# An eight-core pre-norm decoder kernel: one period per item in the layers, values projected ahead, key blocks mixed on 32-row tiles, quads scored in pairs

## Chip, cores and metric

The kernel runs on the 8 NeuronCores of one Trainium2 chip. Each core takes 2 of the 16 sequences and runs the same program; nothing passes between cores. The metric is the device time in microseconds of the slowest core.

## The reference

The state x has 16 sequences of 256 tokens with 128 channels, all in float32. Three stages follow each other:

```python
x = x + self_attention(layernorm(x))          # 16 heads of 8, causal
x = x + cross_and_self(layernorm(x), ctx)     # 16 heads of 8, ctx of 64 tokens
x = x + transformer(layernorm(x))             # 6 layers, below
for i in range(6):
    x = attn_layer(shift_tokens(x), Wqkv[i], ...) + x    # 16 heads of 64
    x = ffn_layer(shift_tokens(x), ...) + x              # LN, 341 hidden, gated by GELU
```

In a layer's attention queries and keys are normalised to length 1, scaled and rotated (rotary with a scale by position). Tokens lie in 8 windows of 32, and a query sees the keys of its own window and of the one before: `sim = q @ k * 8`, masked, softmax over 64 keys, times the values, and then `Wo`. `shift_tokens` moves half of the channels by one token.

## The kernel before, in words

`attention_blocks` (from line 235) runs the first two stages. A unit is two heads of one sequence (self-attention) or four (cross-attention): 16 units in the first block, 24 in the second, of which 8 are cross units. TensorE scores a unit (lines 650 to 672), adds the causal mask by a matmul with the identity, VectorE takes maxima (571 to 582), ScalarE exponentials (455), TensorE turns the probabilities (695, 699), ScalarE or VectorE copies them, and TensorE mixes the values (703 to 728). Every head is scored over all 128 rows, from queries that are zero outside the head's channels. Between the blocks TensorE multiplies each head's value and output weights of layer 0 (`multiply_weights`, line 199), and ScalarE takes the products into `w_vo` (line 212).

`transformer_layers` (from line 803) runs 12 items, item n being layer n // 2 of sequence n % 2. All queues are written out by hand; an engine runs its list in order and waits for semaphores. For one item:
- `project` (1281): queries and keys of 16 heads, 8 steps of 512 columns. Each product is split into three fp32r matmuls (high by high, low by high, high by low parts). ScalarE squares (1000), VectorE multiplies by two tables (1150, 1151), GpSimd adds the halves (927) and rotates (937), TensorE sums squares over a head (1308), ScalarE takes logarithm and exponential for the inverse norm (1010, 1012), VectorE lays the results down in `k_t` and `q_t` (1161).
- `scores` (1333) for each of 4 quads (4 heads): two masks by matmul, then 64 matmuls (8 windows, 2 halves of the head, 4 heads) on four 32-by-32 tiles. An fp32 matmul is two passes, each with a weight load and a matmul instruction of its own, so a quad has 128 such pairs. VectorE takes negative maxima (1172), TensorE adds them by a matmul (`shift`, 1359), ScalarE takes the exponential (1035), VectorE sums and inverts (1178, 1183), GpSimd normalises (944), TensorE turns (1375), ScalarE copies (1042).
- `mix` (1379): windows of the token state itself, turned by TensorE (`turn_windows`, 1311) into `xw`, are mixed by the probabilities, into 16 heads by 128 channels; `attend` (1393) then applies the products of value and output weights of 16 heads, 32 passes of 256 columns. No values are projected.
- The feed-forward part: mean and variance by matmul, `hidden` (1406) in three blocks of two matmuls, GELU on ScalarE (1058) between two loads of its function table (1084, 1088), gate on VectorE (1238), output matmuls (1458).

TensorE's list for period `it` starts with the scores of item `it`, with the feed-forward part of item `it - 1` between them; then come the projections of item `it + 1` and the mix and attend of item `it`. Item 0 is projected ahead of the loop. Once a layer one transfer of 2632 KB brings the next weights into `raw` (SP, line 905), after everything that reads `raw` is done; ScalarE rounds them (177), GpSimd makes the low parts (183) and the tables (193, 194).

## Time and profile before

| | |
|---|---|
| median of 3 runs | 811.86 us (810.96 to 812.64) |
| the profiled execution | 811.91 us |
| its slowest core (5), first to last instruction | 810.0 us |
| TensorE matmul busy / weight load busy | 700.4 us (86%) / 537.8 us (66%) |
| VectorE / ScalarE / GpSimd busy | 453.4 / 377.8 / 322.0 us |
| first instruction of the six layers (VectorE, L1129) | at 184.0 us |
| TensorE's granted clock, mean of the core | 0.953 of full |
| instruction queue | 76 packets, 1.25 MB |

The profile is of one execution. PE is TensorE's matmuls, PEld its weight loads, DVE VectorE, ACT ScalarE, POOL GpSimd, SP the engine that issues transfers. Matmuls are pipelined: a record's duration holds the latency, so spacing of starts, not duration, tells the rate. In the rows below "L" is the line, `out<-in` are the tensors (t_ shared, f_ of the layers, a_ of attention), and a bracket gives the idle time ahead of an instruction and what ended it; "issue" means that nothing in the profile was waited for. The cores' spans lie between 798.5 and 810.0 us.

### The profile page before, as it was taken

How to read it: one execution, taken by the hardware profiler on the slowest of the kernel's cores; microseconds unless marked ns; L12 is line 12 of the kernel's file. 1: busy time of each engine (PE TensorE's matmuls, PEld its weight loads, DVE VectorE, ACT ScalarE, POOL GpSimd, SP SyncE). 2: the span in 40 equal slices, each digit the busy share in tenths (PEclk: the TensorE clock that was granted, in tenths of full speed). 3: DMA queues.
4: the chain of work that ended last, by engine and by line, in shares of the span. 5: the costliest groups of instructions: out<-in, count | busy, mean ns of one | idle time of the engine just before them, and what ended most of it. 6: DMA issues, size and time to landing. Idle time of an engine off the chain costs nothing. (4 is left out here: it accounts for less than half of the span.)

```text
span 810.0 us, 22262 instructions; the slowest of 8 cores (798.5 to 810.0 us)
## 1 busy us (share of the span) xinstructions
PE 700.4 (86%) x9570; PEld 537.8 (66%) x9570; DVE 453.4 (56%) x888; ACT 377.8 (47%) x711; POOL 322.0 (40%) x314
## 2 busy tenths in 40 slices
PE   4998899967799888998979979798798998988876
PEld 2776577755667667676667857677567776776644
DVE  4554454436484674937648375573755738566312
ACT  4554654534263544735347443573535735264411
POOL 3202000006385651856428563384624836244100
PEclk9997799987899999999999999999999999999958
DMA  7000000003000300003000030000300000000000
GB/s 229 2 1 1 1 1 2 1 1 133 4 1 3 133 3 3 0 4 135 2 2 2 3 134 2 3 1 4 134 2 2 2 3 1 2 3 1 4 0 14
DMA packets 3458, 19.83 MB, mean 24 GB/s; under 512 B 672, under 2 KB 2336, under 8 KB 2592
## 3 DMA queue, kind: packets, MB, share of 16 engines
q1 hardware_dynamic: 3360, 18.41, 6.4%
q8 instruction: 76, 1.25, 0.7%
q14 instruction: 22, 0.18, 0.1%
HBM read 18.14 MB, written 0.26 MB: 23 GB/s over the span
## 5 line engine op out<-in xcount | busy, mean ns | idle before, releaser
L944 POOL TENSOR_TENSOR f_prob<-f_prob,f_rden 128x512 f32<-128x512 f32 x48 | 51.8, 1079 | 238.7 <-DVE f_rden L1183 238.6
L937 POOL TENSOR_TENSOR f_rot<-f_up,f_vp 128x512 f32<-128x512 f32 x96 | 133.3, 1393 | 25.0 <-DVE t_k_t L1161 24.3
L927 POOL TENSOR_TENSOR f_sqs<-f_sq 128x256 f32<-128x256 f32 x96 | 69.2, 734 | 126.7 <-ACT f_sq L1000 126.7
L1353 PE MATMUL f_pscore<-t_k_t,t_q_t 32*32 32x64 f32 x6144 | 103.3, 217 | 12.8 <-issue 12.7
L1353 PEld LDWEIGHTS f_pscore<-t_k_t,t_q_t 32*32 32x32 f32 x6144 | 92.0, 106 | 26.7 <-issue 26.7
L1402 PE MATMUL f_plast<-f_y_t,t_w_vo 128*128 128x256 f32 x384 | 88.2, 389 | 1.5 <-ACT f_y_t L1049 0.8
L1308 PE MATMUL f_plast<-f_sqs,t_head_ones 128*128 128x256 f32 x192 | 66.9, 438 | 24.3 <-POOL f_sqs L927 22.7
L1402 PEld LDWEIGHTS f_plast<-f_y_t,t_w_vo 128*128 128x128 f32 x384 | 74.0, 195 | 14.4 <-ACT f_y_t L1049 2.4
L1294 PE MATMUL f_pqk<-f_xs_hi,t_wqk_hi 128*128 128x256 f32 x192 | 65.4, 341 | 20.8 <-issue 20.8
L1150 DVE TENSOR_TENSOR f_up<-f_pqk,t_straight 128x512 f32<-128x512 f32 x96 | 65.6, 684 | 30.2 <-POOL f_rot L937 14.3
L1000 ACT ACTIVATE f_sq<-f_pqk 128x512 f32<-128x512 f32 x96 | 54.6, 592 | 36.0 <-PE f_pqk L1296 35.0
L1172 DVE TENSOR_REDUCE f_negmax<-f_pscore 128x8 fp32r<-128x512 f32 x48 | 33.1, 690 | 65.1 <-PE f_pscore L1353 64.8
L1035 ACT ACTIVATE f_prob<-f_pscore 128x512 f32<-128x512 f32 x48 | 28.6, 596 | 80.1 <-PE f_pscore L1362 80.1
L1308 PEld LDWEIGHTS f_plast<-f_sqs,t_head_ones 128*128 128x128 f32 x192 | 30.5, 198 | 52.8 <-POOL f_sqs L927 51.8
L1151 DVE TENSOR_TENSOR f_vp<-f_pqk,t_crossed 128x512 f32<-128x512 f32 x96 | 65.3, 680 | 0.0
L1387 PE MATMUL f_pscore<-f_prob_t,t_xw 64*128 64x512 f32 (+2 forms) x240 | 60.8, 582 | 1.6 <-ACT f_y_t L1049 1.6
L1294 PEld LDWEIGHTS f_pqk<-f_xs_hi,t_wqk_hi 128*128 128x128 f32 x192 | 38.3, 200 | 27.0 <-issue 23.5
L1295 PE MATMUL f_pqk<-f_xs_lo,t_wqk_hi 128*128 128x256 f32 x192 | 56.1, 292 | 0.0
L1296 PE MATMUL f_pqk<-f_xs_hi,t_wqk_lo 128*128 128x256 f32 x192 | 56.0, 292 | 0.0
L1075 ACT ACTIVATE f_y_t<-f_y_t 128x256 f32<-128x256 f32 x12 | 5.0, 416 | 106.2 <-DVE f_y_t L1225 106.2
L1161 DVE SCALAR_TENSOR_TENSOR t_k_t<-f_rn,f_rot 128x512 f32<-128x512 f32 x48 | 52.0, 1084 | 1.5 <-ACT f_rn L1012 1.5
L1010 ACT ACTIVATE f_rn<-f_plast 128x512 f32<-128x512 f32 x48 | 28.7, 597 | 47.2 <-PE f_plast L1308 47.2
(188 smaller groups left out, 1374.5 us busy)
## 6 DMA issues: line engine op xcount, KB each, us to landing
t_raw<-w_layers SPq DMA_DIRECT2D x6, 2632.0 KB, 10.0
a_w<-w_attn SPq DMA_DIRECT2D x1, 772.0 KB, 6.6
t_trig<-consts SPq DMA_DIRECT2D x1, 512.0 KB, 8.5
a_x<-x SPq DMA_DIRECT2D x1, 256.0 KB, 2.8
out<-stream SPq DMA_DIRECT2D x1, 256.0 KB, 2.3
t_ident<-consts SPq DMA_DIRECT2D x1, 64.0 KB, 2.5
a_causal<-consts SPq DMA_DIRECT2D x1, 64.0 KB, 3.4
a_ctx_t<-ctx_t SPq DMA_DIRECT2D x2, 32.0 KB, 6.5
```

The source lines that it names most:

```text
L927: nc.gpsimd.tensor_tensor(out=sqs[:, m % 2], in0=sq[:, m % 2, 0], in1=sq[:, m % 2, 1], op=ALU.add)\
L937: nc.gpsimd.tensor_tensor(out=rot[:, k % 3], in0=up[:, m % 2], in1=vp[:, m % 2, ::-1, :], op=ALU.add).then_inc(rotated, 1)
L1000: nc.scalar.activation(sq[:, m % 2].rearrange("p a n -> p (a n)"), p_qk[:, m % 2, :], ACT.Square)\
L1150: nc.vector.tensor_tensor(out=up[:, m % 2], in0=src, in1=straight[:, slot, t], op=ALU.mult)
L1151: nc.vector.tensor_tensor(out=vp[:, m % 2], in0=src, in1=crossed[:, slot, t], op=ALU.mult).then_inc(scaled, 1)
L1294: nc.tensor.matmul(out, hi, xs_hi[:, n % 2, :], start=True, stop=False)
L1295: nc.tensor.matmul(out, hi, xs_lo[:, n % 2, :], start=False, stop=False)
L1296: last = nc.tensor.matmul(out, lo, xs_hi[:, n % 2, :], start=False, stop=True)
L1308: nc.tensor.matmul(p_norm[:, t * T:(t + 1) * T], head_ones[:], sqs[:, m % 2, :], start=True, stop=True)\
L1353: last = nc.tensor.matmul(out[r, KEYS * w:KEYS * (w + 1)], q_t[r, j, ab, WINDOW * w:WINDOW * (w + 1)], k_t[r, j, ab, WINDOW * w:WINDOW * w ...
L1387: last = nc.tensor.matmul(p_score[:, odd, at_j * P:to_j * P].rearrange("p (j n) -> p j n", n=P), xw[r, p, :], prob_t[r, at_j:to_j, p, :], ...
L1402: last = nc.tensor.matmul(p_att, w_vo[:, layer_of(it) % 2, 8 * (head % 2) + head // 2, :], y_t[:, head, :], start=(head == 0), stop=(head ...
```

## The change

In the attention stage heads 2d and 2d + 1 of a unit are replaced by two heads in neighbouring 32-row groups of the queries and keys, each scored on its own 32 rows (`q_m[rows[n], ...]` by `k_m[rows[n], ...]`); outputs are laid out to match, and the rows of the output weights are reordered on the host. The keys are set by one ScalarE operation in place of four operations, and only half of the query tiles are made ahead of the first unit. The weight products and `w_vo` are gone.

In the layers the values are projected (`values`, four matmuls of 512 columns from the token state by `Wv`) and copied by ScalarE. `mix` runs per pair of quads: 64 matmuls with 32 rows (one block of keys) and 64 output columns, 32 or 64 moving columns wide, in four turns that each wait for the one before on TensorE itself. `attend` is 8 matmuls an item. `scores` takes two quads at once: quad q of a pair writes its own bank, with heads shifted by q column groups, so eight tiles are named in a row. Maxima, exponentials, sums and normalising run over 1024 columns; the maxima are subtracted on VectorE in PSUM in place of TensorE's `shift`. Projections are multiplied by both tables in one VectorE instruction, inverse norms stay in PSUM, and `sqs` and `rot` have four buffers. Queries, keys and values of item t, and mix, attend and feed-forward of item t - 1 run in one period t. The weights come in two transfers, `raw_qk` and a double-buffered `rest`; biases of a layer are summed at its own start.

A shortened diff; ScalarE's and GpSimd's new lists are left out. On ScalarE, after `square(t, 6)`, come the square of the centred state, in every second period the rounding of the next weights, `invert_deviation`, `invert_norms(t, 2)`, `exponentials(t, 0)`, `square(t, 7)`, the table load, three GELUs, the table load back, `invert_norms(t, 3)` and `copy_turned(t, 0)`. GpSimd makes the next tables at the end of every second period.

```diff
-    wv = wqkv[:, :, 2 * INNER:].reshape(DEPTH, DIM, 8, P)
-    w[:, :, W_V[0]:W_V[1]] = wv.transpose(0, 3, 2, 1).reshape(DEPTH, P, INNER)
-    wo = np.asarray(inp["L0_ffn_Wo"]).reshape(DEPTH, 8, P, DIM)
+    w[:, :, W_V[0]:W_V[1]] = wqkv[:, :, 2 * INNER:]
+    heads = [4 * (2 * u + q) + (2 * half + c - q) % 4
+             for u in range(QUADS // 2) for half in range(2) for q in range(2) for c in range(2)]
+    wo = np.asarray(inp["L0_ffn_Wo"]).reshape(DEPTH, HEADS, DIM_HEAD, DIM)[:, heads].reshape(DEPTH, 8, P, DIM)
     w[:, :, W_O[0]:W_O[1]] = wo.transpose(0, 2, 1, 3).reshape(DEPTH, P, INNER)
...
-        self.raw = sb("raw", [P, W_COLS])
+        self.raw_qk = sb("raw_qk", [P, 2 * INNER])
+        self.rest = sb("rest", [P, 2, W_COLS - W_REST])
...
                     for n in range(2):
-                        h = 2 * d + n
-                        q, k = q_m[:, h % 4, at_s:at_s + T], k_tiles[h // 4][:, at_s:at_s + T]
-                        nc.tensor.matmul(s[:, n, 0:P], q[:, 0:P], k[:, 0:P], start=True, stop=True)
-                        nc.tensor.matmul(s[:, n, P:384], q[:, P:T], k, start=False,
-                                         stop=True, skip_group_check=True)
+                        nc.tensor.matmul(s[:, n, 0:P], q_m[rows[n], r, at_s:at_s + P], k_m[rows[n], at_s:at_s + P],
+                                         start=True, stop=True)
+                    for n in range(2):
+                        nc.tensor.matmul(s[:, n, P:384], q_m[rows[n], r, at_s + P:at_s + T], k_m[rows[n], at_s:at_s + T],
+                                         start=False, stop=True, skip_group_check=True)
+                    for n in range(2):
...
-                    pe.wait_ge(t_layer.w_in, 16)
-                    for q in range(4):
-                        multiply_weights(nc, t_layer, q, bank[q // 2][:, q % 2, :])
-                else:
-                    sum_bias(nc, t_layer, p_out[:, 0, :])
+                if blk:
+                    pe.wait_ge(t_layer.rest_in, 16)
+                    sum_bias(nc, t_layer, 0, p_out[:, 0, :])
...
+                sp.wait_ge(hi_made, layer)
                 sp.wait_ge(lo_made, 2 * layer)
-                sp.wait_ge(tables_set, 2 * layer)
-                sp.wait_ge(vo_sum, 4 * layer)
-                sp.wait_ge(b1_sum, layer)
-                sp.wait_ge(b1_set, layer)
-                sp.dma_start(raw[:], w_layers[layer]).then_inc(w_in, 16)
+                sp.dma_start(tiles.raw_qk[:], w_layers[layer][:, 0:W_REST]).then_inc(qk_in, 16)
+                if layer >= 2:
+                    sp.wait_ge(out_set, SEQS * (layer - 1))
+                sp.dma_start(rest[:, layer % 2, :], w_layers[layer][:, W_REST:W_COLS]).then_inc(rest_in, 16)
...
+            def highest(n, u):
+                if is_item(n):
+                    k = PAIRS * n + u
+                    dve.wait_ge(scored, k + 1)
+                    s4 = all_windows(p_score[:])
+                    nc.vector.tensor_reduce(highs[:, u], s4, AX.X, ALU.max).then_inc(maxed, 1)
+                    dve.wait_ge(maxed, k + 1)
+                    nc.vector.tensor_tensor(out=s4, in0=s4, in1=highs[:, u].unsqueeze(3).broadcast_to(s4.shape),
+                                            op=ALU.subtract).then_inc(lowered, 1)
...
+                    src = p_qk[:, m % 2, :].unsqueeze(1).broadcast_to([P, 2, 2 * T])
+                    nc.vector.tensor_tensor(out=turns[:, k % 2].rearrange("p c a n -> p c (a n)"), in0=src,
+                                            in1=tables[:, slot, of].rearrange("p c a n -> p c (a n)"), op=ALU.mult)\
+                        .then_inc(scaled, 1)
...
+            def values(n, c):
+                if is_item(n):
+                    if c == 0:
+                        pe.wait_ge(shifted_in, n + 1)
+                        pe.wait_ge(rest_in, 16 * (layer_of(n) + 1))
+                        if n:
+                            pe.wait_ge(exped, PAIRS * n)
+                    else:
+                        pe.wait_ge(v_set, 4 * n + 2)
+                    wv = columns(layer_of(n), W_V)
+                    for half in range(2):
+                        nc.tensor.matmul(p_score[:, half, :], xs[:, n % SEQS, c * P:(c + 1) * P],
+                                         wv[:, 512 * half:512 * half + 512], start=True, stop=True).then_inc(v_sum, 1)
+            def scores(n, u):
+                if is_item(n):
+                    pe.wait_ge(laid, PROJ * n + 4 * (u + 1))
+                    if u:
+                        pe.wait_ge(exped, PAIRS * n + 1)
+                    else:
+                        pe.wait_ge(v_set, 4 * (n + 1))
+                    for q in range(2):
+                        nc.tensor.matmul(p_score[:, q, :], ident_b[:], mask[:], start=True, stop=True)
+                    for w in range(WINDOWS):
+                        for ab in range(2):
+                            for q in range(2):
+                                for i in range(4):
+                                    r = slice(32 * i, 32 * i + 32)
+                                    to = 32 * ((i + q) % 4)
+                                    last = nc.tensor.matmul(by_block(p_score[to:to + 32, q, :])[:, w],
+                                                            q_t[r, 2 * u + q, ab, WINDOW * w:WINDOW * (w + 1)],
+                                                            k_t[r, 2 * u + q, ab, WINDOW * w:WINDOW * w + KEYS],
+                                                            start=False, stop=True, skip_group_check=True)
+                    last.then_inc(scored, 1)
...
+            def mix(n, u):
+                if is_item(n):
+                    k = PAIRS * n + u
+                    pe.wait_ge(turned_out, 2 * (k + 1))
+                    if u == 0:
+                        pe.wait_ge(v_set, 4 * (n + 1))
+                    for turn in range(4):
+                        if turn:
+                            pe.wait_ge(mix_row, 3 * k + turn)
+                        for tile in range(TOKEN_TILES):
+                            for q in range(2):
+                                for half in range(2):
+                                    row = (turn + half) % 4
+                                    block = 4 * tile + row
+                                    windows = 2 if block + 1 < WINDOWS else 1
+                                    r = slice(32 * row, 32 * row + 32)
+                                    for c in range(2):
+                                        g = 2 * half + c
+                                        head = 4 * (2 * u + q) + (g - q) % 4
+                                        cols = slice(q * T + WINDOW * block, q * T + WINDOW * (block + windows))
+                                        last = nc.tensor.matmul(
+                                            p_mix[64 * c:64 * c + 64, half, cols].rearrange("p (b n) -> p b n", n=WINDOW),
+                                            v[r, n % SEQS, tile, DIM_HEAD * head:DIM_HEAD * (head + 1)],
+                                            prob_t[r, u, q, 2 * tile:2 * tile + windows, WINDOW * g:WINDOW * (g + 1)],
+                                            start=turn == 0 and tile == 0 and q == 0, stop=True, skip_group_check=True)
+                        last.then_inc(mixed if turn == 3 else mix_row, 1)
+            def attend(n, u):
+                if is_item(n):
+                    pe.wait_ge(mixed_a, PAIRS * n + u + 1)
+                    pe.wait_ge(mixed_v, PAIRS * n + u + 1)
+                    if u == 0 and n:
+                        pe.wait_ge(out_set, n)
+                    wo = columns(layer_of(n), W_O).rearrange("p (c n) -> p c n", n=P)
+                    for half in range(2):
+                        for q in range(2):
+                            last = nc.tensor.matmul(p_sum, wo[:, 4 * u + 2 * half + q, :], y_t[:, u, half, q, :],
+                                                    start=u == 0 and half == 0 and q == 0,
+                                                    stop=u == PAIRS - 1 and half == 1 and q == 1)
+                    last.then_inc(attended, 1)
...
+            for t in range(ITEMS + 1):
+                split_inputs(t)
+                highest(t - 1, 1)
+                scale(t, 0)
+                copy_mix(t - 1, 0)
+                denominators(t - 1, 1)
+                if prepares_ffn(t):
+                    dve.wait_ge(rest_in, 16 * (layer_of(t) + 1))
+                    take_ffn_weights(nc, dve, tiles, layer_of(t), p_out)
+                scale(t, 1)
+                scale(t, 2)
+                lay(t, 0)
+                lay(t, 1)
+                scale(t, 3)
+                copy_mix(t - 1, 1)
+                scale(t, 4)
+                add_attention(t - 1)
+                lay(t, 2)
+                lay(t, 3)
+                centre(t - 1)
+                scale(t, 5)
+                scale(t, 6)
+                highest(t, 0)
+                divide_deviation(t - 1)
+                lay(t, 4)
+                denominators(t, 0)
+                gate_hidden(t - 1, 0)
+                lay(t, 5)
+                gate_hidden(t - 1, 1)
+                scale(t, 7)
+                gate_hidden(t - 1, 2)
+                lay(t, 6)
+                lay(t, 7)
+                add_ffn(t - 1)
...
+            for t in range(ITEMS + 1):
+                project(t, 0)
+                project(t, 1)
+                mix(t - 1, 0)
+                if prepares_ffn(t):
+                    sum_next_bias(layer_of(t))
+                values(t, 0)
+                project(t, 2)
+                sum_squares(t, 0)
+                if prepares_ffn(t):
+                    pe.wait_ge(b1_set, layer_of(t) + 1)
+                attend(t - 1, 0)
+                turn_probs(t - 1, 1)
+                project(t, 3)
+                project(t, 4)
+                mix(t - 1, 1)
+                sum_squares(t, 1)
+                attend(t - 1, 1)
+                values(t, 1)
+                average(t - 1)
+                project(t, 5)
+                project(t, 6)
+                scores(t, 0)
+                variance(t - 1)
+                sum_squares(t, 2)
+                project(t, 7)
+                for m in range(3):
+                    hidden(t - 1, m)
+                sum_squares(t, 3)
+                turn_probs(t, 0)
+                feed_out(t - 1)
+                scores(t, 1)
```

## Rows read from the trace of the kernel before

**Rows 1.** VectorE line 1220: how often it ran, first and last start.

```profile
L1220 DVE TENSOR_TENSOR f_y_t<-f_plast,t_x x12: 425/425/425, 253.9 to 794.1; 128x256 f32<-128x256 f32 x12
```

**Rows 2.** Busy us of the engines, 246 to 794 us; then clock, DMA.

```profile
246.00:794.00 548.00, 483.09 (x7696) 376.43 (x7694) 317.18 (x569) 255.29 (x454) 267.36 (x254) 0.97 0.06 22
```

**Rows 3.** TensorE in time (start, us, idle before); last the page's queue.

```profile
306.42 1.59 PEld L1353 LDWEIGHTS f_pscore<-t_k_t,t_q_t 32*32 32x32 f32 x109 [0.58 <-issue]
...
309.68 0.26 PEld L1353 LDWEIGHTS f_pscore<-t_k_t,t_q_t 32*32 32x32 f32 x14 [0.21 <-issue]
...
310.15 1.70 PEld L1353 LDWEIGHTS f_pscore<-t_k_t,t_q_t 32*32 32x32 f32 x114 [0.22 <-issue]
...
317.68 0.15 PEld L1353 LDWEIGHTS f_pscore<-t_k_t,t_q_t 32*32 32x32 f32 x7 [0.33 <-issue]
...
510.69 0.82 PE L1353 MATMUL f_pscore<-t_k_t,t_q_t 32*32 32x64 f32 x42 [1.82 <-issue]
...
q8 instruction: 76, 1.25, 0.7%
```

**Rows 4.** TensorE's matmuls in one self-attention unit, in order of time.

```profile
100.62 0.63 PE L726 MATMUL a_ps<-a_prob_t,a_v_a 128*32 128x256 f32 x4
...
101.40 0.49 PE L668 MATMUL a_ps<-t_straight,t_w_vo 128*128 128x128 f32 x2
...
103.04 0.82 PE L699 MATMUL a_ps<-t_ident,a_prob 128*128 128x128 f32 x6
...
103.79 0.63 PE L726 MATMUL a_ps<-a_prob_t,a_v_a 128*32 128x256 f32 x4
```

**Rows 5.** Groups by line, attend and mix: busy us, mean ns, idle.

```profile
L1402 PE MATMUL f_plast<-f_y_t,t_w_vo 128*128 128x256 f32 x384 | 88.2, 389 | 1.5 <-ACT f_y_t L1049 0.8
...
L1387 PE MATMUL f_pscore<-f_prob_t,t_xw 64*128 64x512 f32 (+2 forms) x240 | 60.8, 582 | 1.6 <-ACT f_y_t L1049 1.6
```

**Rows 6.** Mixing of a cross unit, TensorE in order of time.

```profile
124.14 1.07 PE L716 MATMUL a_ps<-a_prob_t,a_vc_a 128*32 128x128 f32 x16
```

**Rows 7.** Between the two attention blocks, in order of time.

```profile
79.25 1.12 DVE L506 TENSOR_SCALAR a_xn<-a_x_mid,a_moments,a_rstd 128x128 f32<-128x128 f32 x4
...
82.88 1.12 PE L623 MATMUL a_ps<-t_ident,a_xn 128*128 128x128 f32 x4
```

**Rows 8.** Half a projection, TensorE in order of time.

```profile
323.07 0.28 PE L1294 MATMUL f_pqk<-f_xs_hi,t_wqk_hi 128*128 128x256 f32 x1
...
323.42 0.28 PE L1294 MATMUL f_pqk<-f_xs_hi,t_wqk_hi 128*128 128x256 f32 x1
```

**Rows 9.** Scoring, line 1353: ns min/median/max, first and last start.

```profile
L1353 PE MATMUL f_pscore<-t_k_t,t_q_t x6144: 211/214/312, 207.3 to 764.4; 32*32 32x64 f32 x199
```

**Rows 10.** Groups by line for durations: busy us, mean ns, idle.

```profile
L1161 DVE SCALAR_TENSOR_TENSOR t_k_t<-f_rn,f_rot 128x512 f32<-128x512 f32 x48 | 52.0, 1084 | 1.5 <-ACT f_rn L1012 1.5
...
L944 POOL TENSOR_TENSOR f_prob<-f_prob,f_rden 128x512 f32<-128x512 f32 x48 | 51.8, 1079 | 238.7 <-DVE f_rden L1183 238.6
...
L1161 DVE SCALAR_TENSOR_TENSOR t_q_t<-f_rn,f_rot 128x512 f32<-128x512 f32 x48 | 33.1, 689 | 0.0
...
L1084 ACT ACT_TABLE_LOAD x12 | 15.4, 1283 | 0.2
...
L177 ACT CAST t_wqk_hi<-t_raw 128x2048 fp32r<-128x2048 f32 x6 | 11.4, 1899 | 0.1
...
L1058 ACT ACTIVATE f_y_t<-f_pqk,t_b 128x256 f32<-128x256 f32 x24 | 10.1, 472 | 1.8 <-PE f_pqk L1413 1.8
...
L536 DVE COPY a_o_t<-a_ps 128x1024 f32<-128x1024 f32 x4 | 4.9, 1222 | 7.2 <-PE a_ps L716 4.3 <-PE a_ps L728 2.8
```

**Rows 11.** An exponential and the sum behind it, in order of time.

```profile
308.63 0.60 ACT L1035 ACTIVATE f_prob<-f_pscore 128x512 f32<-128x512 f32 x1 [2.38 <-PE f_pscore L1362]
...
309.26 0.69 DVE L1178 TENSOR_REDUCE f_den<-f_prob 128x8 f32<-128x512 f32 x1 [0.34 <-ACT f_prob L1035]
```

**Rows 12.** Busy us of the engines, 771.8 to 788.9 us; then clock.

```profile
771.80:788.90 17.10, 14.65 (x35) 7.92 (x35) 2.77 (x4) 2.93 (x5) 0.00 (x0) 0.50 0.00 0
```

More of the change, by code:

```diff
@@ L858, in transformer_layers @@
[L858 to L867 removed]
+        sqs = sb("sqs", [P, 4, T])
```

1018 lines of the change are left out of this document (416 added, 602 removed).

## The prediction

> **What bounds the kernel now.** I read the windows of the stages first, then one instruction that runs once an item, then TensorE's weight loads in order of time with the idle time put down to "issue", last the groups by line for durations. The six layers begin at 184 us of core 5's span of 810.0 us. The profiled execution took 811.91, so 1.9 us lie around the span; the median of the runs, 811.86, is the same, and the sum is made against the profiled execution. The layers run 12 items (6 layers x 2 sequences). The sum behind the attend (VectorE, L1220) starts first at 253.9 and last at 794.1 [rows 1]: 540.2 / 11 = 49.1 us an item. From 246 to 794 us TensorE is busy 88% of the time and the next engine, VectorE, 58% [rows 2]. So an item ends when TensorE's queue ends, or when something that this queue waits for in order does.
>
> The item holds one more limit. Scoring a quad is 128 pairs of weight load and matmul, and 109 of them issue in 1.59 us, 14.6 ns a pair, on four row tiles. But it breaks off: pairs resume at 306.42 and at 310.15 behind "issue" gaps, and again at 317.68 [rows 3]. From 306.42 to 310.15 the queue issues 109 + 14 pairs of scores, one shift, two variance passes and two masks, (109 + 14 + 1 + 2 + 2) x 2 = 256 instructions, in 3.73 us. The next 7.53 us hold 508 and a few waits. The instruction queue moves 1.25 MB in 76 packets [rows 3], 16.4 KB each, and 9570 loads and as many matmuls by 76 are 252 a packet. I read: TensorE's instructions come in blocks of 256, and one is usable 3.7 us after the last was begun. TensorE now outruns that only inside the quads. Beside a weight transfer one gap is 1.82 us [rows 3].
>
> **Attention stage.** A self-attention unit now repeats after 3.17 us, and TensorE's starts leave no rest: mixing 0.78, scores 1.64, transposes 0.75 [rows 4]. The change scores both heads of a unit at once, in different 32-row tiles. Of a head's 0.82 us the matmuls (384 columns in two passes, at 0.23 for 256 [rows 5]) are 0.69, the mask 0.13. Two at once are 0.69 + 0.26, and 0.2 for changes of tile, since going to 32-row tiles shows a gap of 0.21 [rows 3]: 1.15, a unit 2.68, 0.49 less. Times 30 intervals: 15 us; bounds 0 (no overlap, or the softmax chain takes over) and 19. The eight cross units spread their outputs over four column groups where two alternate now. Two overlap already: 16 passes of 128 columns take 1.07 us, six full-width ones 0.82 [rows 6, 4]. I take 0.3 each, 2.4. The weight products between the blocks (L207) go: the normalised tokens were ready at 80.37 but turned at 82.88 [rows 7], 2.5. One key operation in place of four: 1.1. Sum 21 us; the layers start at 163.
>
> **An item in the layers**, laid out along TensorE's queue.
> *First half, up to the first scores.* Seven projections at 0.70 (three matmuls in 0.35 [rows 8]) are 4.9. Two sums of squares (4 passes) and two attends (16 passes) and the mean (2): 22 passes at 0.23, 5.1; the attends had 32 passes before. Values are new, 8 passes of 512 columns, 3.5. Transposes 0.9. Two mixes, each of 128 pairs on 32-row by 64-column tiles, are new: at the rate of the scoring pairs 1.87, and four drains, as each turn waits for TensorE's own last matmul (0.21 [rows 9] and a handoff), 0.25 each: 2.8, twice 5.6. The bounds are 1.9 a mix (no drain) and 4.7 (column tiles one after another); I take the low end with drains, as row tiles [rows 3] and column tiles [rows 6] each overlap in the nearest rows. Changes of tile, five, 1.0. Together 21.0. The old mix (60.8 us in 12 items [rows 5], 5.1 each), the turned windows, the weight products and the four shifts go; all lay in this queue.
> *Scores, two pairs of quads.* A pair is 256 pairs of load and matmul. With eight tiles at work: 1.87, masks 0.45, tile change 0.23: 2.55 us. But 512 instructions span two block boundaries, 1.3 us apart at that pace, and blocks come 3.7 apart: 2.4 more, 5.0 a pair, 10.0 an item, **no less than four quads now**. In the last scores, two projections and the first mix, 800 instructions in a row, a third boundary waits 0.65.
> *The chain between the two scores.* Reduce and subtract over 1024 elements, 1.22 each (the 1024-wide copy [rows 10]), and handoffs, 2.75. Exponential 1.0 (512 elements take 0.60 [rows 11], 2048 take 1.90 [rows 10]) and square 0.6; table load 1.28; GELU 0.47 and the gate as long; the third hidden block 1.1, since its PSUM bank is now the first one's; GELU 0.47; table back 1.28; norms' logarithm and exponential 1.2; two lays of 0.69 [rows 10]. With 0.05 for a handoff (an exponential ends at 309.23, VectorE starts at 309.26 [rows 11]): 12.2. Normalising (1.08 for 512 [rows 10], so 2.1), transposes, feed-out and copies lie beside this.
> Sum: 21.0 + 10.0 + 0.65 + 12.2 = 43.85. Every second item has bias sums and next weights, 0.7 on average, and a weight transfer that holds up blocks, 1.6, so 0.8. Half clock for one short stretch an item, 0.5. And 0.5 for the waits of the first half on VectorE. **46.3 us an item** against 49.1. VectorE's 28 us and GpSimd's 24 an item [rows 2] stay about as long and hidden; if the next projections no longer covered the normalising, its 2.1 would count, twice an item. GpSimd's tables after the last rotation run into the next period's first 3 us, where nobody waits for them. In SP's queue the weights are two transfers now, the second behind the outputs of the layer before last; it lands an item ahead of its first reader.
>
> **Ends.** Item 0: 23.3 us from 184 to the first score at 207.3 [rows 9] as now, with the first scores (5.0) and maxima (2.5) put inside, the last scores 5.0, and 2.7 of lays pushed behind: 38.5. After the last scores: maxima 2.5, exponential 1.0, sums 1.4, normalise 2.1, transposes 1.1, copies 1.2, mix 2.8, copy 0.6, attend 2.0, handoffs 0.5, then 16.8 from the attend's end (0.95 ahead of 794.1) to the span's end as now, and 1 for a block: 33.
> Span: 163 + 38.5 + 11 x 46.3 + 33 = 743.8; time **746 us**.
>
> In this trace a gap stands at every 256th instruction of dense scoring [rows 3]. The Trainium skill (Runtime: NRT & Kernel Launch, Instruction fetch mechanics) tells of the same blocks of 256 instructions, but calls the cost of crossing one mostly hidden. By that rule the sum would be 684, which is the first rival.
>
> **Rivals.**
> *Blocks arrive in time* (12%): no stall at a boundary, minus 2 x 2.4 + 0.65 and the 0.2 of others, 5.6 an item, 62 us: 684. Against it: three boundaries in [rows 3] keep 3.7 us.
> *Longer chains* (15%): VectorE and GpSimd disturb each other; now the key lay takes 1.08 where the query lay takes 0.69 [rows 10], and the new queues have more waits in a row. 3 us an item more: 779.
> *Column tiles of one row group do not overlap* (8%), so that scoring in pairs does not do what it says. Scores 1.2 more a pair (3.7 issued, 1.85 stalled, in place of 5.0 less masks), mixes 1.9 more each, less 0.65: 5.5 an item, 806. [Rows 6] speak against it, for full-height tiles.
> *Half clock, slower than before* (5%). The granted clock fell to 0.50 for 17.1 us in which TensorE was busy for 14.65 [rows 12]; over the layers it is 0.97 [rows 2], 6% of the time at half. More rests in the queue could call it in every item. It would double the 21.0 and 1.5 of the rest, 22.5 an item at worst. From 6 us an item, 27% of the time at half clock, the kernel is slower than before; at half of the time it is 746 + 124 = 870.
> The forecast's own case has 60%, 717 to 772: 15 us of the attention stage may stay away, the drains may be 0 or 0.5 each. The range of 8 in 10 is 682 to 792; it leaves out the last two rivals and part of the others. A measurement can tell 0.2%, 1.6 us, from no change. From the cases: faster 0.94, within 0.01, slower 0.05.
>
> **What would show it.** Pairs of quads as 256 pairs with an issue gap near 2.4 us inside; if they run through in 1.9 us, or boundaries lie closer than 3.7, the first rival holds. Eight matmuls started in 56 ns show column tiles overlapping, 110 ns refute it. A mix near 2.8 us. Items 46 us apart; self-attention units at 2.7 in place of 3.17. The forecast is wrong if TensorE rests for VectorE or ScalarE more than 10 us an item, or if the clock over the layers is below 0.9.

## The result and the profile after

The changed kernel takes 816.92 us (median of 20 runs, 812.25 to 861.54), the kernel before, on the same chips, 811.31 (20 runs). The ratio is 1.0069 (95% interval 1.0044 to 1.0094): slightly slower, where 746 was forecast. On another chip it was 1.010 (1.006 to 1.014). In some executions the cores of one die show a lower clock and the time is some per cent longer: the medians above count them, the ratios and all times of the runs further on leave them out. The profiled execution took 813.63 us; its slowest core is core 3.

The page of the kernel after (busy time, the clock in tenths by slice, the instruction queue), then the windows of the layers:

```profile
PE 657.1 (81%) x11922; PEld 498.0 (61%) x11922; DVE 429.7 (53%) x705; ACT 356.6 (44%) x637; POOL 288.6 (36%) x288
...
PEclk9998699959699897997989968989899898999967
...
q8 instruction: 94, 1.54, 0.8%
```

```profile
200.00:794.00 594.00, 489.99 (x10488) 388.35 (x10488) 323.75 (x438) 253.94 (x420) 259.75 (x251) 0.87 0.06 21
```

The change did its work: TensorE is busy for 82% of this window where it was 88 [rows 2], VectorE's and ScalarE's work fell (453.4 to 429.7 and 377.8 to 356.6 us in the span). The third column from the end has the finding: the granted clock is 0.87 where it was 0.97. In no core was it above 0.90 over the span.

The first and the last attention sum of an item (VectorE), and where the layers begin (the memset of the epsilon):

```profile
L1171 DVE TENSOR_TENSOR f_x<-f_plast,t_x x12: 424/425/426, 236.2 to 795.4; 128x256 f32<-128x256 f32 x12
```

```profile
L1102 DVE MEMSET f_eps<- x1: 59/59/59, 174.8 to 174.8; 128x1 f32 x1
```

(795.4 - 236.2) / 11 = 50.84 us an item, against 49.1 [rows 1]. By terms, against the sum of the prediction: the layers start at 174.8 in place of 163 (11.8 more), eleven items are 49.9 more, item 0 and the end 61.4 + 16.5 = 77.9 in place of 71.5, 6.4 more. Together 68.1, all of the way from 743.8 to the span of 811.9.

Now a pair of quads at the first place of an item, TensorE's loads in order of time, and the windows around it:

```profile
342.74 1.83 PEld L1305 LDWEIGHTS f_pscore<-t_k_t,t_q_t 32*32 32x32 f32 x181 [0.42 <-issue]
346.73 0.99 PEld L1305 LDWEIGHTS f_pscore<-t_k_t,t_q_t 32*32 32x32 f32 x75 [2.16 <-issue]
```

```profile
343.00:347.10 4.10, 2.11 (x214) 1.94 (x193) 1.66 (x2) 0.30 (x1) 3.25 (x4) 0.99 0.02 4
347.10:350.50 3.40, 3.40 (x63) 2.78 (x49) 2.47 (x3) 0.82 (x2) 0.00 (x0) 0.50 0.02 5
361.30:366.10 4.80, 3.48 (x259) 2.81 (x259) 1.70 (x4) 0.41 (x1) 1.46 (x4) 1.00 0.03 7
366.10:370.90 4.80, 3.27 (x87) 2.76 (x89) 3.68 (x3) 2.00 (x3) 0.99 (x2) 1.00 0.01 3
370.90:381.10 10.20, 10.11 (x88) 7.60 (x85) 3.82 (x6) 2.35 (x4) 3.81 (x3) 0.50 0.01 2
381.10:391.00 9.90, 9.62 (x169) 8.36 (x168) 5.56 (x6) 4.87 (x10) 6.05 (x7) 1.00 0.01 2
```

181 loads issue in 1.83 us, 10 ns each on eight tiles, then the next block of instructions is late by 2.16 us, as predicted. Then the clock falls to its lower level, 1.2 GHz, for 3.4 us. The second place (361.3) ends with a longer fall, 10.2 us, that begins inside the item's first mix. TensorE is busy for 10.11 of those 10.20 us: work that takes twice its time looks like a full engine. This is what the long stretch holds, with the matmuls ahead of it:

```profile
364.68 1.43 PE L1305 MATMUL f_pscore<-t_k_t,t_q_t 32*32 32x64 f32 x122 [1.30 <-issue]
...
368.24 0.28 PE L1262 MATMUL f_pqk<-f_xs_hi,t_wqk_lo 128*128 128x256 f32 x1 [1.35 <-issue]
...
369.17 3.76 PE L1349 MATMUL f_pmix<-f_prob_t,f_v 32*64 32x64 f32 x128
372.85 2.72 PE L211 MATMUL f_plast<-t_rest 128*128 128x1 f32 x12
375.44 3.76 PE L1286 MATMUL f_pscore<-t_rest,f_xs 128*128 128x512 f32 x4
```

I counted over all eight cores, 230 to 780 us of each. **After** has 166 falls to 0.50, **before** 41. Each is put down to the operation whose matmul TensorE had started last. 86 begin in the scores or the projection, sums of squares and variance next to them (group A), 78 in the mix, the bias sum or the values behind it (group B); two lie elsewhere. From an item's first sum to the next, half clock takes 10.7 us after and 2.5 before (means of 88 items). A line through the 88 pairs (length of the item, its time at half clock, one constant for each item number) gives **0.43 us an item for each us at half clock (standard error 0.03), and 45.6 us at full clock**. The laid-out sum without its clock term was 45.8. The same line through a second profile of the same kernel (section 7) has 0.35 and 46.7. So such a constant is known to about 1 us, and a difference between two kernels that is smaller is not shown by it.

The chain of waits of TensorE in the whole span (waiting line, total us, times, longest):

```profile
PE f_pscore L1305 <- issue: 50.3, 28, 3.4
PE f_pmix L1392 <- DVE f_hid L1188: 22.8, 11, 2.6
...
PE f_pmix L1323 <- DVE f_hid L1188: 6.7, 11, 0.6
PE f_pscore L1298 <- DVE t_q_t L1133: 6.5, 12, 1.0
PE f_pmix L1349 <- issue: 6.4, 6, 2.7
```

Two kinds of rest, then: late blocks in the scores, 50.3 us, and waits for the gate (VectorE's product behind GELU), 29.5 us. The question for the runs: which of them, or what else, calls the falls.

### The profile page after: what moved, and what is told of

It is laid out like the page before. It is cut to its first block and busy times, and to the rows that moved or that the text cites. A ratio compares the mean times of both kernels' runs of the same rounds, so it can differ in the third digit from the quotient of the medians.

```text
span 811.9 us, 26556 instructions; the slowest of 8 cores (799.3 to 811.9 us)
## 1 busy us (share of the span) xinstructions
PE 657.1 (81%) x11922; PEld 498.0 (61%) x11922; DVE 429.7 (53%) x705; ACT 356.6 (44%) x637; POOL 288.6 (36%) x288
## 5 line engine op out<-in xcount | busy, mean ns | idle before, releaser
L1121 DVE TENSOR_TENSOR f_turns<-f_pqk,t_tables 128x1024 f32<-128x1024 f32 x96 | 115.7, 1215 | 56.7 <-ACT f_sq L996 56.4
L936 POOL TENSOR_TENSOR f_rot<-f_turns 128x512 f32<-128x512 f32 x96 | 121.4, 1270 | 31.3 <-DVE f_turns L1121 31.3
L1305 PE MATMUL f_pscore<-t_k_t,t_q_t 32*32 32x64 f32 x6144 | 74.5, 230 | 50.3 <-issue 50.3
L1349 PE MATMUL f_pmix<-f_prob_t,f_v 32*64 32x64 f32 (+1 forms) x3072 | 77.8, 242 | 14.1 <-issue 6.4
L1349 PEld LDWEIGHTS f_pmix<-f_prob_t,f_v 32*64 32x64 f32 x3072 | 62.8, 150 | 29.1 <-PE f_pmix L1349 16.8
L1142 DVE TENSOR_REDUCE f_highs<-f_pscore 128x16 f32<-128x1024 f32 x24 | 29.4, 1224 | 91.0 <-PE f_pscore L1305 91.0
L943 POOL TENSOR_TENSOR f_prob<-f_prob,f_rden 128x1024 f32<-128x1024 f32 x24 | 46.7, 1947 | 48.6 <-DVE f_rden L1155 48.6
L1286 PE MATMUL f_pscore<-t_rest,f_xs 128*128 128x512 f32 x96 | 61.8, 779 | 0.0
L1392 PE MATMUL f_pmix<-f_xn,t_w 128*128 128x256 f32 x144 | 39.8, 417 | 25.6 <-DVE f_hid L1188 22.8
L1133 DVE SCALAR_TENSOR_TENSOR t_k_t<-f_plast,f_rot 128x512 f32<-128x512 f32 x48 | 33.1, 689 | 37.9 <-ACT f_plast L1006 27.0
L1365 PE MATMUL f_plast<-f_y_t,t_rest 128*128 128x256 f32 x192 | 50.6, 410 | 1.7 <-DVE f_y_t L1162 0.9
L1260 PEld LDWEIGHTS f_pqk<-f_xs_hi,t_wqk_hi 128*128 128x128 f32 x192 | 43.3, 226 | 13.6 <-issue 11.1
```

What stands on the lines that cost most here:

```text
L936: nc.gpsimd.tensor_tensor(out=rot[:, k % 4], in0=turns[:, k % 2, 0], in1=turns[:, k % 2, 1, ::-1, :], op=ALU.add).then_inc(rotated, 1)
L1121: nc.vector.tensor_tensor(out=turns[:, k % 2].rearrange("p c a n -> p c (a n)"), in0=src, in1=tables[:, slot, of].rearrange("p c a n -> p ...
L1260: nc.tensor.matmul(out, hi, xs_hi[:, n % 2, :], start=True, stop=False)
L1286: nc.tensor.matmul(p_score[:, half, :], xs[:, n % SEQS, c * P:(c + 1) * P], wv[:, 512 * half:512 * half + 512], start=True, stop=True).the ...
L1305: last = nc.tensor.matmul(by_block(p_score[to:to + 32, q, :])[:, w], q_t[r, 2 * u + q, ab, WINDOW * w:WINDOW * (w + 1)], k_t[r, 2 * u + q, ...
L1349: last = nc.tensor.matmul(p_mix[64 * c:64 * c + 64, half, cols].rearrange("p (b n) -> p b n", n=WINDOW), v[r, n % SEQS, tile, DIM_HEAD * h ...
```

## The experiments

Fifteen runs, two of them repeats, on several chips, each beside the kernel before. Where an item is given "at full clock", it is the constant of the same kind of line as above, with a term for the further level of the clock where a run has it (last section). The expectations of half clock an item leave the last item of each core out (10.0 for the changed kernel, where the line's mean is 10.7); the text says so where it follows them. All are edits of the changed kernel but the ones that say otherwise.

**1. Fill the rests behind GELU.**

```diff
+ def keep_busy(n, count):      # bf16, 128 x 256, into p_moment
+     nc.tensor.matmul(p_moment, ident_b[:], mask[:, 0:T], start=True, stop=True)   # x count
  hidden(0); hidden(1)
+ keep_busy(16)
  hidden(2); sum_squares(t, 3)
+ keep_busy(6)
  turn_probs(t, 0)
+ keep_busy(4)
```

> 26 matmuls of bf16, 128 x 256, are added in each item where TensorE rests behind GELU (16 ahead of the last hidden matmul, 6 ahead of the transposes, 4 ahead of the feed-forward's output): 2.8 us of work an item, of which some 0.5 to 1.0 does not fit into the rests of 2.8 us. Theory A (TensorE's clock falls because it rests): the falls that begin within 10 us of the first add of the attention go away, the half-clock time falls from 10.7 to 6-8 us an item and the kernel gains 0.5 to 1.5 us an item: 800 to 812 us. Rival B (the clock falls because of load or for a reason outside the core): half clock stays at 10-12 us an item and the work that does not fit is paid: 823 to 830 us.

817.5 us (2 executions, 814.8 and 820.3). TensorE's rest an item falls from 9.1 to 6.4 us, but 159 falls remain (A 89, B 70) and half clock takes 11.1 us an item. Of the clock rival B holds: these rests call no fall. Its time, 823 to 830, was missed, as nearly all of the added work fitted into the rests. The Trainium skill (TensorE: Matmul & The Clock Gate, HAM oscillation) warns of rests between bursts as what lowers the clock. Here over a quarter of the rest went and 159 of 166 falls stayed, so it was not these rests that lowered it.

**2. Cut the pairs, or score on four tiles at a time.**

```diff
# spread: scores(n, u, half) does windows 4*half to 4*half+3
  project(t, 5)
+ scores(t, 0, 0)
  project(t, 6)
- scores(t, 0)
+ scores(t, 0, 1)              # the second pair likewise, around project(t+1, 0)
# quads:
- for w: for ab: for q: for i:
+ for q: for w: for ab: for i:
```

> Each pair of scores is cut into two halves of 128 matmuls with one projection of six matmuls between them; nothing is left out. Theory A (TensorE's blocks of 256 instructions come late, and what is issued between two bursts is time in which the next block arrives): the stall inside each pair falls from 2.2-2.4 us to 1.1-1.3, 2.2 us an item, 24 us in all, and as the rests are shorter the time at half clock falls below 10.7 us an item: 780 to 795 us beside 817. Rival B (the stall is a fixed price of each block boundary, wherever it falls, and the half clock is called by something else than the rests): 812 to 825 us, half clock 10 to 11 us an item.

> Within a pair the two quads are scored one after the other, 128 matmuls each, where they alternated four by four; nothing is left out. Theory A (what bounds a pair is the arrival of its instructions, 256 in 3.7 us or more): a pair still takes 4.9 us and the kernel 814 to 820 us, whether or not four tiles alone are slower than eight. Rival B (it is the alternation over eight tiles that gives 10 ns a matmul): 12 to 15 ns a matmul, 0.5 to 1.2 us more a pair, 830 to 845 us.

Cutting (spread): 812.69 us, ratio 1.0031 (1.0004 to 1.0058). Of A's 86 falls at most 19 are left, B has 81. A cut pair takes 4.7 us at full clock where a whole one takes 5.2, so 1.0 us an item and not 2.2. And the item at full clock, 46.5, is not shown to be shorter. Late blocks moved: stalls inside the scores fell by 1.5 us an item, those in the mix rose by 0.7. Theory A missed its number in part because a block boundary that is not paid in one place can be paid in the next place that issues fast. Half clock takes 8.9 us an item. In the profiled execution the slowest core (813.6 us) is one of two at a further level of the clock (last section); the other six end by 802.9, where the changed kernel's slowest ends at 811.9. So the ratio probably understates what the cut is worth.

Four tiles at a time (quads): 807.19 us (3 of 11 executions), ratio 0.9936 (0.990 to 0.997), again later 809.48 (7 of 13), 0.9976 (0.993 to 1.002). The pair in the trace of that kernel:

```profile
306.08 2.09 PE L1305 MATMUL f_pscore<-t_k_t,t_q_t 32*32 32x64 f32 x143
310.30 1.77 PE L1305 MATMUL f_pscore<-t_k_t,t_q_t 32*32 32x64 f32 x113 [2.12 <-issue]
```

14 ns a matmul in place of 10: eight tiles are faster, as rival B said, and a pair takes 5.7 us in place of 5.2. Yet the kernel is faster than the changed one: A has 24 falls (19 in the second run), half clock takes 6.3 us an item, and 4.3 us less of it are worth 1.8, more than the 1.0 that two pairs are longer. Neither theory had that.

**3. Take out half of the score instructions, then half of the mix too.**

```diff
# dense:
- for ab in range(2):          # scores
+ for ab in range(1):
+ # and four masks for each of the two
# dense_mix, also:
- for turn in range(4):        # mix
+ for turn in (0, 2):
+     # seven bf16 matmuls of 128 x 256 ahead of each
```

> Leaves out half of the score matmuls (the second 32 of each head's 64 rows) and puts in their place six more bf16 matmuls of 512 columns a pair, the same 1.3 us of TensorE's time in 122 fewer instructions. Theory A (late blocks make the stalls, and the rests call the half clock): the stall of 2.4 us a pair is gone, 4.8 us an item, and the half clock falls from 10.7 us an item to 3 or less, 3.3 us more: 720 to 740 us. Rival B (the stalls go, but the half clock has another cause and stays): 760 to 770 us with 10 us an item at half clock. Rival C (the stall is not of the instruction count): 810 to 820 us.

> The kernel with half of its score matmuls replaced, and now half of each mix as well: it leaves out turns 1 and 3 of every mix (64 of 128 matmuls) and puts 14 bf16 matmuls of 128 x 256 in their place, 1.5 us. Theory C (the mix's 32-row tiles call the falls that were left, 36 in the mix, 4 in the bias sum and 30 in the values behind it): fewer than 20 falls in all in the eight cores' items, half clock from 3.7 to under 1.2 us an item, so 1 to 1.3 us an item less: 716 to 722 us. Rival B (the falls come of the place in the item, behind the scores): 60 or more falls, 3 us or more an item at half clock, 729 to 735 us.

Dense: 732.4 us. A falls from 86 to 2, B has 73 where it had 78. The stall in the scores is zero:

```profile
321.49 1.90 PE L1299 MATMUL f_pscore<-t_mask,t_ident_b 128*128 128x512 bf16 x8
323.32 1.48 PE L1306 MATMUL f_pscore<-t_k_t,t_q_t 32*32 32x64 f32 x128
```

Dense_mix: 711.74 us. B falls from 73 to 27, half clock, without the last item, from 3.7 to 1.2 us an item. "Fewer than 20 falls in all" was missed, there are 28 between the first item's first sum and the last one's; half clock is where theory C had it, and the time is below its 716 to 722. An item is 1.8 us shorter, of which the clock explains about 1.3 (2.9 us less of it, at the 0.45 of dense). The windows from 200 to 690 us, core 3 of dense, then of dense_mix:

```profile
200.00:690.00 490.00, 434.87 (x7530) 328.93 (x7528) 318.70 (x432) 252.33 (x417) 256.27 (x249) 0.95 0.07 24
```

```profile
200.00:690.00 490.00, 436.96 (x6470) 330.38 (x6468) 322.38 (x438) 254.42 (x421) 257.19 (x249) 0.97 0.07 24
```

TensorE's busy time is the same within 0.5%; what changed is the kind of its work. So what calls the falls of group B lies in what the mix issues, with TensorE shown busy nearly all the while. But three things changed with the edit: half of the 32-row matmuls are full ones, two of the three waits between turns are gone, and the late blocks inside the mix take 0.55 us an item in place of 1.01. The run does not separate them; section 4 helps with the waits.

**4. Full matmuls inside the mix.** Three bf16 matmuls of 128 x 256 in each wait between two turns, on the changed kernel and on both of section 2.

> In every mix, three bf16 matmuls of 128 x 256 are added in each of the three waits of 0.30 us between its turns (1.9 us of work an item that these waits nearly cover; they write a bank that is free). Nothing is left out. In the changed kernel 69 of 166 falls of the clock begin inside a mix or the bias sum behind it, though TensorE shows busy there. Theory C (a burst of tiles of 32 rows, with its waits for the drain, leaves TensorE's array so empty that the clock falls, and full matmuls in the waits hold it): fewer than 25 falls begin there, half clock falls from 10.0 us an item to 5-7, and the item by 1.5 to 2.5 us: 790 to 802 us. Rival B (the clock falls there for what was issued before, the stalls of the scores): as many falls as before, 817 to 823 us.

> The same additions in the mix, on the kernel that scores its quads one after the other. There 47 of 105 falls begin in the mix or the bias sum and 24 in the values behind it. Theory C: half clock falls from 5.8 us an item to under 2.5, the item from 49.6 to 48: 790 to 797 us. Rival B: 806 to 811 us.

> The same additions in the mix, on the kernel whose pairs of scores are cut in half by a projection; there 72 of 110 falls begin in the mix or the bias sum. Theory C: half clock falls from 10.4 us an item to under 3 and the item from 49.9 to 46.5-47.5 us: 775 to 790 us, the fastest of all. Rival B: 812 to 818 us.

831.5, 821.64 and 826.73 us (2, 5 and 1 executions), above every range forecast. Falls of group B: 78 to 38, 71 to 36, 81 to 61, with all 32-row matmuls kept. So the falls go the way of theory C, though not as far: 29 are left in the mix and bias sum of mixfill, where it had fewer than 25, and half clock is 7.5, 4.1 and 6.8 us an item (without the last) where it had 5-7, under 2.5 and under 3. The time does not follow: the additions are not covered, and an item at full clock costs 1.0 us more (47.9 against 47.0, quads), while the mix goes from 7.1 to 8.8 us. In mixfill A keeps 79. In these runs a further level of the clock appears (last section).

**5. Move the mix.** Quads one after the other, and ahead of the item's first mix either the third projection with the first sums of squares, or the values.

> Quads one after the other, and the first mix of the item moved behind the third projection and the first sums of squares (1.9 us of full matmuls more between the scores and the mix). Theory C (the clock falls where two bursts of 32-row tiles lie close together): the 71 falls in the mix, the bias sum and the values go down to under 40, half clock from 5.8 to under 4 us an item, less 0.7 us an item, less a wait of up to 0.4 us for the third projection's bank: 800 to 808 us. Rival B (the burst of the mix alone calls the fall, wherever it lies): half clock as before, 808 to 813 us.

> Quads one after the other, and the values' first two matmuls of 512 columns (1.7 us) ahead of the item's first mix, between it and the second pair of scores; the mix moved back by 1.7 us and by a wait of up to 0.5 us for the exponential. Theory C (with more full matmuls between the scores and the mix the clock stays up): the 71 falls in mix, bias sum and values go below 45, half clock from 5.8 to under 4.3 us an item: 800 to 806 us. Rival B (no effect on the clock): the wait is paid, 808 to 813 us. If the mix, moved back, holds up the transposes and the projections behind it as it did when a projection and the sums of squares went ahead (3 us of waits an item): 830 us or more.

848.18 and 831.07 us (4 and 2 executions). The first is far off; the second is the third case named, the held-up mix, 830 or more. At full clock the items take 49.0 and 48.2 us (47.0 without the move). In the second, the values wait for the exponential, and copies, table products and projections stand behind the late mix (group by line, TensorE, last column idle time; the changed kernel has 0.0 here):

```profile
L1286 PE MATMUL f_pscore<-t_rest,f_xs 128*128 128x512 f32 x96 | 54.2, 693 | 20.6 <-ACT f_prob L1022 20.6
```

The falls did not go, they moved: 42 and 57 in group B, but 87 and 69 elsewhere. Of these, 29 in each kernel lie in the sums of squares right behind the item's second mix, where there were 3 without the move; counted with B, they make 71 and 86, no fewer than the 71 before. So theory C's forecast for the falls failed. The move adds waits, so it does not separate "two bursts near each other" from "a burst near a wait". That stays open.

**6. Quads apart, and the best of both.**

```diff
# quads_apart: quad, projection, quad at both places
# cut_first: first place eight tiles, cut by a projection; second place one quad after the other
- scores(t, 0)
+ scores(t, 0, 0); project(t, 6); scores(t, 0, 1)
+ if u: order = quad after quad
```

> One quad, a projection, the other quad: the quads of a pair one after the other (as before the change) with a projection of six matmuls between them; nothing is left out. From the measured parts: scores lose 1.0 to 1.5 us an item of stall against the kernel with the quads back to back, half of which comes back in the mix, as it did when the pairs were cut (theory A: block boundaries move on with the instruction count); four tiles at a time keep the clock falls out of the scores (theory C). Item 48.7 to 49.2 us, half clock 5 to 6 us an item: 798 to 805 us, faster than both kernels. If the stall comes back in full: 806 to 810 us.

> First pair of an item: eight tiles in turn, cut in two by a projection (64 matmuls each half); second pair: one quad after the other, uncut. Nothing is left out. Put together from the measured parts: at full clock the item of the kernel with quads one after the other, 47.0 us, less 1.1 for the first pair (4.6 in place of 5.7), 45.9, if the stall that it loses falls into the waits for the gate behind it; half clock as there, 5.5 to 6.5 us an item at 0.39 each, if cutting alone keeps the falls out of the first pair: item 48.2 to 48.5, 792 to 799 us. If the stall comes back in the projections or the mix: 803 to 807 us. If eight tiles call the falls even when cut: half clock above 8 us an item, 808 us or more.

Quads_apart: 810.13 us (3 executions), ratio 0.9991 (0.996 to 1.002), above its range and at the edge of the case in which the stall comes back in full. The scores shrink from 11.9 to 10.4 us an item, the mix grows from 7.1 to 8.0 and has 67 falls. All eight cores of its profile are at the further level of the clock for 124 to 137 us, which costs about 0.8 us an item (an estimate: 130 us at 0.07, in 11 items). Cut_first: **799.93 us (4 executions), ratio 0.986 (0.981 to 0.991), faster than both kernels** and just above its range; the changed one had 1.010 on that chip. Its two pairs, the first place cut, then the second:

```profile
340.39 1.48 PE L1308 MATMUL f_pscore<-t_k_t,t_q_t 32*32 32x64 f32 x128
342.70 0.75 PE L1308 MATMUL f_pscore<-t_k_t,t_q_t 32*32 32x64 f32 x52
344.32 0.99 PE L1308 MATMUL f_pscore<-t_k_t,t_q_t 32*32 32x64 f32 x76 [0.86 <-issue]
357.95 1.99 PE L1308 MATMUL f_pscore<-t_k_t,t_q_t 32*32 32x64 f32 x134
```

45.6 us an item at full clock, where 45.9 was forecast; 6.7 at half clock; A 14, B 75. At the first place the stall is 0.86 behind a projection, where a whole pair had about 2. That what is left of it is covered by the waits for the gate is argued, not shown. Only 3 of A's 14 falls lie at the first place: eight tiles in turn hardly call falls there when cut.

**7. The attention stage, and the changed kernel again.**

> The attention stage's pairing undone (queries and zero-filled keys over 128 rows, heads h=2d+n, unit by unit 3.17 us in place of 2.70), with the changed layers behind it; the weight products that the stage held stay out. If the pairing carries the whole gain of the attention stage, the layers start at 180 to 184 us where they start at 171-176, and the kernel takes 824 to 828 us beside 817. If the units' 0.47 us each are given back elsewhere (rival: half clock in the second block, the waits between the blocks), the layers start less than 4 us later: 818 to 820 us.

> The kernel with the quads one after the other, once more, beside the changed kernel on the same chip: 803 to 808 us where the kernel before takes 811 to 812, ratio 0.990 to 0.996, and 1.2 per cent under the changed kernel. Theory: 4.3 us an item less at half clock than the changed kernel, worth 1.8, and 1.3 more for the matmuls on four tiles. If the first comparison was chance, both stand alike at 812 to 817.

> The changed kernel as it is: 814 to 818 us, ratio to the kernel before 1.004 to 1.009, 9.5 to 11 us an item at half clock in every core. If the half clock were a thing of one chip or one run, it would differ here by more than 2 us an item.

Pairing undone: 829.35 us (3 executions), ratio 1.021 (1.015 to 1.027). The first matmuls of the mixing of successive units, TensorE in order of time, with the pairing undone and then in the changed kernel:

```profile
40.29 0.63 PE L705 MATMUL a_ps<-a_prob_t,a_v_a 128*32 128x256 f32 x4
...
43.46 0.63 PE L705 MATMUL a_ps<-a_prob_t,a_v_a 128*32 128x256 f32 x4
```

```profile
37.56 0.63 PE L713 MATMUL a_ps<-a_prob_t,a_v_a 128*32 128x256 f32 x4
...
40.17 0.63 PE L713 MATMUL a_ps<-a_prob_t,a_v_a 128*32 128x256 f32 x4
...
43.20 0.63 PE L713 MATMUL a_ps<-a_prob_t,a_v_a 128*32 128x256 f32 x4
```

3.17 us a unit there (43.46 - 40.29), 2.61 and 3.03 in turn here, 2.82 in the mean. The layers start at 181.3 us with the old pairing (mean of eight cores), 173.0 with the new: 8.3. But half clock up to there is 17.2 us with the old and 30.1 with the new. Over the 88 cores of eleven runs with the new pairing the start is 162.6 + 0.35 for each us at half clock (0.02), over the 16 of before and this run 175.5 + 0.36: at equal clock the pairing is worth 12.9 us, and 4.5 go back to the clock. The kernel before starts its layers at 181.8, so the products that left the stage brought 0.5. Of the 30 intervals between such mixings 22 became shorter or would have at full clock. The last two of each run (2.5, 2.6 us), the one behind the cross units (4.76) and the last of the first block (1.99) are the same in both, and the step over the cross units went from 15.55 to 12.81 us. So the first case holds for the start of the layers; the time is above its 824 to 828.

Quads_again is in section 2: 1.2 per cent under the changed kernel (0.9976 against 1.010), as forecast, but level with the kernel before, where 0.990 to 0.996 was expected. After_again: 818.86 us (6 executions), ratio 1.010, 11.1 us an item at half clock, 163 falls (A 93, B 70): the half clock is the kernel's, not a chip's.

## Why the prediction was wrong

**The step that failed** is the clock term, "half clock for one short stretch an item, 0.5". No row is given for it. It fits the kernel before, with its 2.5 us an item at half clock, which scored four tiles at a time and mixed on tall tiles; the changed kernel does neither. It measured 10.7 us an item at half clock, 4.6 us of time (10.7 x 0.43; 3.9 by the repeated profile's line): 50.2 in the mean of the cores, 50.8 in the slowest.

This term is 4.1 us an item too small, 45 of the 68 us that the span missed. By itself it would have made 791, the edge of the stated range and still faster than before. The kernel became slower because the attention stage (11.8 us, some 4.5 of them the clock again) and the ends (6.4) missed the same way.

The last rival named the cause ("More rests in the queue could call it in every item") and got 5%. Its price was right: 10.7 us are 21% of an item, 22.5 x 0.21 = 4.7. Its turning point, 27% of the time, was not reached. Its cause was half right: not rests in general, but the new bursts of 32-row tiles, at the first place with the late block in them, at the second with the mix.

Step by step:
- *Blocks of 256, 3.7 us apart, so scores no faster in pairs*: held in the main. The 94 packets hold 2 x 11922 instructions, 254 each. A pair takes 5.2 us to its successor at full clock (5.0 forecast), 2.04 of it stall (2.4). By the rule of the Trainium skill (Runtime: NRT & Kernel Launch, Instruction fetch mechanics) that the crossing is mostly hidden, the time would have been 684; the 50.3 us of issue waits speak against it here.
- *The item laid out*: 45.6 at full clock (46.7 in the repeat), 45.8 forecast. That these agree so closely is partly luck, as errors of both signs cancel. *Mix*: 2.97 (2.8).
- *Eight tiles overlap, 256 pairs in 1.87*: 10 ns a matmul, so 2.6 us for 256, where 7.3 ns was forecast and four tiles take 14.6. Eight start in 81 ns, between the two signs, 56 and 110: they overlap, but not fully. A shorter stall hid part of the 0.7 us.
- *The third boundary, 0.65*: 1.35 in the rows above, 0.9 in the mean of the items.
- *Attention stage, 21*: 9 in the mean of the cores. A unit takes 2.82 where 2.68 was forecast, 0.34 less and not 0.49, and 22 intervals shorten, not 30: 7.5 in place of 15. The cross units brought 2.7 (2.4). The weight products brought 0.5 (2.5). At equal clock the pairing is worth 12.9 in place of 18.5, of which 4.5 went back to the clock.
- *Ends, 71.5*: 77.9, with 33 us of them at half clock, for which the sum has no term.
- *Column tiles not overlapping*: refuted for the mix (2.97, not 4.7), in part for the scores. *Longer chains*: refuted. Waits for VectorE are 29.5 us for the gate in the span, under 3 an item.
- *"Wrong if the clock over the layers is below 0.9"*: it was 0.87.

**The cause, as far as shown.** Falls of group A need the pair of eight tiles with the late block inside: cutting, fewer instructions or four tiles at a time each remove seven tenths or more. Falls of group B go with what the mix issues: 73 to 27 with half of its 32-row matmuls and two of three waits replaced, 78 to 38 and 71 to 36 with all of them kept and full matmuls in the waits. Filling the rests behind GELU does nothing. What it is in such a burst that the clock answers to, how much of the array works, how many tiles at once or the short waits inside it, was not separated.

## What to carry to other kernels

A change from full-height matmuls to packed 32-row tiles has to be costed at both levels of the clock, since the engine can be shown busy and still lose its clock: look at the clock by window around the nearest dense tile bursts, and try cutting a long burst with full matmuls (a projection between two halves took 86 falls to 19 or fewer). Full matmuls between two such bursts did not help here. With late instruction blocks, count instructions per stretch and put the boundary where another wait covers it (the cut pair ahead of the gate); a stall that is only pushed on comes back at the next fast stretch. A faster tile pattern can be the slower choice: four tiles at 14 ns won over eight at 10 in an uncut pair. And a forecast that gives a clock term a small size has to say from which rows, and what it would be if the new stretches behaved otherwise.

## What the runs showed of the hardware

The granted clock has a further level, 0.81, in seven of the fifteen profiles, the repeated changed kernel's among them, and not in the two that stand at the start of the comparison. Core 3 of quads_apart (windows, then clock and DMA):

```profile
183.00:198.00 15.00, 13.32 (x294) 10.35 (x293) 10.32 (x11) 7.88 (x12) 10.72 (x11) 0.81 0.07 23
210.00:267.00 57.00, 52.42 (x1141) 42.12 (x1143) 32.16 (x41) 23.79 (x40) 23.85 (x27) 0.81 0.01 3
```

It comes in pairs of cores (6 and 7 in spread, 4 and 5 in busy, all four pairs in quads_apart), from some 183 us on, and ends near 344 us, but for one pair of mixfill (649 us). An item is 0.07 to 0.09 us longer for each us at that level. The Trainium skill (TensorE: Matmul & The Clock Gate, Seeing it yourself) tells of a limit at 13/16 of the clock for a whole die once three of its cores run dense matmuls; the level agrees with the 0.81, but here two cores of a die have it while the other two do not.
